# Expert layers: rows gathered by an inverted list, outputs scattered to token order

### Which function is being tuned?

```python
def _L0_ffn_ref(x, router_w, router_b, w1, b1, w2, b2):    # 8 experts, hidden 1024, one per token
    logits = jnp.einsum('bsd,de->bse', x, router_w) + router_b
    top1 = jnp.argmax(jax.nn.softmax(logits, axis=-1), axis=-1)
    out = jnp.zeros_like(x)
    for i in range(E):
        h = jnp.einsum('bsd,df->bsf', x, w1[i]) + b1[i]
        a, g = jnp.split(h, 2, axis=-1)
        y = jnp.einsum('bsh,hd->bsd', a * jax.nn.sigmoid(g), w2[i]) + b2[i]
        out = out + jnp.where((top1 == i)[..., None], y, 0.0)
    return out

def _L1_ffn_ref(x, router_w, gate_proj, up_proj, down_proj):    # 8 experts, hidden 704, two per token
    probs = jax.nn.softmax(jnp.einsum('btd,de->bte', x, router_w), axis=-1)
    routing_weights, routing_idx = jax.lax.top_k(probs, 2)
    routing_weights = routing_weights / jnp.sum(routing_weights, axis=-1, keepdims=True)
    one_hot = jax.nn.one_hot(routing_idx, NUM_EXPERTS, dtype=x.dtype)
    expert_w = jnp.einsum('btke,btk->bte', one_hot, routing_weights)
    dispatched = jnp.einsum('btd,btke->bted', x, one_hot)
    acts = jax.nn.silu(jnp.einsum('bted,edf->btef', dispatched, gate_proj)) * jnp.einsum('bted,edf->btef', dispatched, up_proj)
    return jnp.einsum('bted,bte->btd', jnp.einsum('btef,efd->bted', acts, down_proj), expert_w)

x = x + _L0_ffn_ref(_layernorm(x, axis=-1), ...)
...
x = x + _L1_ffn_ref(_layernorm(x, axis=-1), ...)
```

### Which lines change?

`route_rows`, the middle block and `combine_rows` become one block, and the loop over groups is unrolled. The first eight groups belong to the eight experts in order, and the groups that an expert needs beyond its first come behind them. LayerNorm, transposes and logits go through in eight units of two tiles, and the normalised rows are stored in token order in `h_rows`. In place of the scatter, a list is inverted on TensorE: the one-hot of each slot's place in its group, times the one-hot of its group scaled by token number (in the second layer by the gate's weight too, as three bfloat16 parts), gives for every slot its token, or nothing. Each group gathers its 256 rows of `h_rows` with two indirect DMAs and scatters its outputs with two more to token order in `y_rows`; empty slots go to rows behind the tokens. In the first layer `y_rows` is then read and added to `x`. In the second the outputs are scaled by the gate's weight, `y_rows` begins as a copy of `x`, the scatters add in DRAM, and a DMA from DRAM to DRAM stores the result. `attention_layer`, which nothing called, is deleted.

```diff
-def attention_layer(nc, name, x, consts, w, raws, dh, cross, masked, causal):
...
-def expert_layer(nc, name, x, consts, w, top, hidden, next_loads):
...
+def expert_layer(nc, name, x, consts, w, top, hidden, next_loads, out=None):
...
+    MORE = GROUPS - E
...
+    KT = top * TILES
+    COLS = 2 if top == 1 else 5
...
-        route_rows(nc, name, x, consts, w, top, E, GR, GROUPS, MOST, xs_rows, slot_u, expert_i, weight, first_weights)
...
-            def groups(eng, group):
-
-                group(0, 0, True, True)
-                group(1, 1, False, True)
-                with eng.Fori(1, GROUPS // 2) as i:
-                    for n in range(2):
-                        group(i * 2 + n, n, False, True)
-                group(GROUPS - 1, 0, False, False)
...
-                    pool.dma_start(ys_rows[ds(g * GR, GR), :].rearrange("(t p) n -> p t n", p=P), YS[n][:, :, :])\
-                        .then_inc(s_ys[n], 16)
...
-        combine_rows(nc, name, x, top, ys_rows, slot_u, weight)
-
-
-def route_rows(nc, name, x, consts, w, top, E, GR, GROUPS, MOST, xs_rows, slot_u, expert_i, weight, first_weights):
...
+    h_rows = nc.dram_tensor(f"{name}_h", (ROWS, DM), F32).ap()
+    y_rows = nc.dram_tensor(f"{name}_y", (ROWS + SLOTS, DM), F32).ap()
...
+        HT = [sb(f"HT{n}", [P, DT, SEQ]) for n in range(2)]
+        SG = [HT[n][:, 0, :] for n in range(2)]
+        H = [HT[n][:, 1, :] for n in range(2)]
...
+        HR = [XR[0], XR[1], YS[0], YS[1]]
...
+            def load(g):
+                n = g % 2
+                if g < E:
+                    e = g
+                else:
+                    e = sp.value_load(expert_i[0:1, g - E:g - E + 1], min_val=0, max_val=E - 1)
+                if g >= 2:
+                    sp.wait_ge(s_wul, (g - 1) * NM)
+                    sp.wait_ge(s_wdl, (g - 1) * NM)
...
-            for z in range(ZDMAS):
-                rows = min(ZROWS, SLOTS - z * ZROWS)
-                zv = xs_rows[z * ZROWS:z * ZROWS + rows, :].rearrange("(p r) n -> p (r n)", p=P)
-                sp.dma_start(zv, zeros[:, 0:rows * DM // P]).then_inc(s_zero, 16)
-
-            sp.wait_ge(s_expert, 1)
-            first_weights(sp, s_first)
+            load(0)
+            for u in range(BATCH):
+                sp.wait_ge(s_h, 2 * u + 2)
+                sp.dma_start(h_rows[u * SEQ:(u + 1) * SEQ, :].rearrange("(t p) n -> p t n", p=P), HR[u % 4][:, :, :])\
+                  .then_inc(s_hs[u % 4], 16)
+            load(1)
+            if out is not None:
+                sp.dma_start(y_rows[0:ROWS, :].rearrange("(t p) n -> p t n", p=P), x[:, :, :]).then_inc(s_acc, 16)
+            for g in range(2, GROUPS):
+                if g == E:
+                    sp.wait_ge(s_expert, 1)
+                load(g)
+            load_ahead(sp, next_loads, s_ahead)
+            sp.wait_ge(s_ys[0], stored(GROUPS - 1))
+            sp.wait_ge(s_ys[1], stored(GROUPS - 2))
+            if out is None:
+                sp.wait_ge(s_wul, GROUPS * NM)
+                for q in range(4):
+                    sp.dma_start(got[:, q * 4 * DM:(q + 1) * 4 * DM].rearrange("p (t n) -> p t n", n=DM),
+                                 y_rows[q * 4 * P:(q + 1) * 4 * P, :].rearrange("(t p) n -> p t n", p=P))\
+                      .then_inc(s_got[q], 16)
+            else:
+                flat = out.rearrange("b s n -> (b s) n")
+                for q in range(2):
+                    sp.dma_start(flat[q * ROWS // 2:(q + 1) * ROWS // 2, :], y_rows[q * ROWS // 2:(q + 1) * ROWS // 2, :])\
+                      .then_inc(s_out, 16)
+                sp.wait_ge(s_out, 32)
...
-            for k in range(top):
-                for T in range(TILES):
-                    pool.indirect_dma_start(out=xs_rows, out_offset=bass.IndirectOffsetOnAxis(ap=slot_u[:, k, T:T + 1], axis=0),
-                                            in_=h[:, T, :], in_offset=None).then_inc(s_sc, 16)
-            pool.wait_ge(s_sc, 16 * top * TILES)
+            def gather(g):
+                n = g % 2
+                if g >= 2:
+                    pool.wait_ge(s_xt, g - 1)
+                for t in range(TT):
+                    pool.indirect_dma_start(out=XR[n][:, t, :], out_offset=None, in_=h_rows,
+                                            in_offset=bass.IndirectOffsetOnAxis(ap=from_u[:, t, g:g + 1], axis=0))\
+                        .then_inc(s_xr[n], 16)
+
+            def scatter(g):
+                n = g % 2
+                pool.wait_ge(s_ye, g + 1)
+                for t in range(TT):
+                    where = bass.IndirectOffsetOnAxis(ap=to_u[:, t, g:g + 1], axis=0)
+                    if out is None:
+                        pool.indirect_dma_start(out=y_rows, out_offset=where, in_=YS[n][:, t, :], in_offset=None)\
+                            .then_inc(s_ys[n], 16)
+                    else:
+                        if t == 0 and g > 0:
+                            pool.wait_ge(s_ys[1 - n], stored(g - 1))
+                        pool.indirect_dma_start(out=y_rows, out_offset=where, in_=YS[n][:, t, :], in_offset=None,
+                                                compute_op=ALU.add).then_inc(s_ys[n], 16)
+
+            for u in range(BATCH):
+                a, b = 2 * u, 2 * u + 2
+                pool.wait_ge(s_mom, 2 * u + 2)
+                pool.tensor_tensor(vareps[:, a:b], mv[:, a:b, 1], consts["ln_eps"][:, a:b], ALU.add).then_inc(s_veps, 1)
+                pool.wait_ge(s_veps, u + 1)
+                pool.tensor_tensor(rstd[:, a:b], vareps[:, a:b], consts["mhalf"][:, a:b], ALU.pow).then_inc(s_rstd, 1)
+            pool.wait_ge(s_ing, 1)
+            pool.tensor_tensor(rhs[:, 1, :, :], in_group[:, :, :],
+                               tile_no[:, :, :].rearrange("p k t -> p (k t)").unsqueeze(2).broadcast_to([P, KT, GROUPS]),
+                               ALU.mult).then_inc(s_c1, 1)
+            for n in range(4):
+                pool.wait_ge(s_hs[n], 32)
+            pool.wait_ge(s_go, 1)
+            gather(0)
+            gather(1)
+            if out is not None:
+                pool.wait_ge(s_acc, 16)
+            for g in range(GROUPS):
+                if g > 0:
+                    if g + 1 < GROUPS:
+                        gather(g + 1)
+                    scatter(g - 1)
+            scatter(GROUPS - 1)
...
+            pe.wait_ge(s_c0, 1)
+            pe.wait_ge(s_c1, 1)
+            if top == 2:
+                pe.wait_ge(s_cw, 3)
+            for i in range(KT):
+                pe.wait_ge(s_oh, i + 1)
+                for t in range(TT):
+                    last = pe.matmul(IDX[:, t * CG:(t + 1) * CG], row_hot[i % OHR][:, t * P:(t + 1) * P], rhs[:, :, i, :],
+                                     start=(i == 0 and t == 0), stop=(i == KT - 1), skip_group_check=True)
+                last.then_inc(s_ohf, 1)
...
+            act.wait_ge(s_ing, 1)
+            act.activation(rhs[:, 0, :, :].rearrange("p t g -> p (t g)"), in_group[:, :, :].rearrange("p t g -> p (t g)"),
+                           ACT.Copy, scale=after1[:, :]).then_inc(s_c0, 1)
...
+            def h_of(u):
+                dve.wait_ge(s_rstd, u + 1)
+                if u >= 4:
+                    dve.wait_ge(s_hs[u % 4], 16)
+                    dve.wait_ge(s_tr, u - 3)
+                for t in range(TT):
+                    T = 2 * u + t
+                    dve.tensor_scalar(HR[u % 4][:, t, :], x[:, T, :], mv[:, T, 0:1], rstd[:, T:T + 1], ALU.subtract, ALU.mult)\
+                       .then_inc(s_h, 1)
+
+            for u in range(BATCH):
...
+                for T in (2 * u, 2 * u + 1):
+                    last = dve.bn_stats(stats[:, T, :], x[:, T, :])
+                step(last)
+                for T in (2 * u, 2 * u + 1):
+                    dve.bn_aggr(mv[:, T, :], stats[:, T, :]).then_inc(s_mom, 1)
+                if u >= 1:
+                    h_of(u - 1)
+            dve.wait_ge(s_load, LOADED)
             dve.memset(ones[:, :], 1.0).then_inc(s_const, 1)
-            dve.wait_ge(s_load, LOADED)
+            h_of(BATCH - 1)
...
+            dve.tensor_tensor(place[:, :, :], rk, iota_gr[:, 0:E].unsqueeze(1).broadcast_to([P, TILES, E]), ALU.add)
+            step(dve.tensor_scalar(beyond[:, :, :], rk, float(GR), None, ALU.is_ge))
+            step(dve.tensor_tensor(beyond[:, :, :], beyond[:, :, :], shift[:, :].unsqueeze(1).broadcast_to([P, TILES, E]), ALU.mult))
+            step(dve.tensor_tensor(place[:, :, :], place[:, :, :], beyond[:, :, :], ALU.add))
+            for k in range(top):
+                last = dve.tensor_tensor(picked[:, k, :, :], place[:, :, :], one_hot[:, k, :, :], ALU.mult)
+            step(last)
+            step(dve.reduce_sum(slot_f[:, :], picked[:, :, :, :].rearrange("p k t e -> p (k t) e"), AXX))
+            step(dve.tensor_tensor(reached[:, :, :], slot_f[:, :].unsqueeze(2).broadcast_to([P, KT, GROUPS + 1]),
```

(197 more changed lines are left out.)

1148 lines of the change are left out of this document (184 added, 964 removed), and 5 rows, old and new, of the table USES.

### What did one profiled run look like?

How to read it: one execution, slowest core, us unless ns; L and a number is a source line. 1 busy time by engine, 2 the same in 40 slices (tenths; PEclk the granted TensorE clock), 3 DMA queues, 4 the chain that set the end, 5 groups by cost and what they waited for, 6 DMA issues and landing times. The chain is left out here.

```text
span 2013.2 us, 38936 instructions
## 1 busy us (share of the span) xinstructions
PE 1625.7 (81%) x13584; PEld 1380.7 (69%) x13584; DVE 1230.4 (61%) x3226; ACT 928.6 (46%) x2237; POOL 514.7 (26%) x766
## 2 busy tenths in 40 slices
PE   4999958998629999917999999858885269999970
PEld 4888735664529999916777777646654169999970
DVE  3666646775338888834555555446664158888852
ACT  1222123555227777714455554525553046666640
POOL 1222232220030000035556566422110410000015
PEclk8999967999759999959999999968997579999995
DMA  4000026541256666720000000055532435655623
GB/s 130 1 0 0 1 57 140 125 114 31 81 183 220 217 210 209 249 58 1 1 1 2 1 1 1 2 118 139 124 83 120 150 127 175 210 191 183 214 76 119
DMA packets 119771, 204.50 MB, mean 102 GB/s; under 512 B 14728, under 2 KB 89160, under 8 KB 115528
## 3 DMA queue, kind: packets, MB, share of 16 engines
q1 hardware_dynamic: 112000, 180.33, 29.7%
q0 software_dynamic: 7648, 22.55, 3.1%
HBM read 157.04 MB, written 45.61 MB: 101 GB/s over the span
## 5 line engine op out<-in xcount | busy, mean ns | idle before, releaser
L2866 ACT ACTIVATE a_PR<-a_S,a_negmax 128x128 f32<-128x128 f32 (+1 forms) x256 | 105.8, 425 | 138.2 <-DVE a_negmax L2798 131.9
L2300 ACT ACTIVATE x_PT<-x_T 128x1024 f32<-128x1024 f32 x128 | 130.8, 1022 | 75.6 <-PE x_T L2429 49.1
L1468 PE MATMUL e1m_U<-e1m_XT_lo,e1m_WU_hi 128*128 128x256 f32 (+1 forms) x552 | 162.9, 295 | 1.4 <-DVE e1m_XT_lo L1559 1.4
L1469 PE MATMUL e1m_U<-e1m_XT_hi,e1m_WU_hi 128*128 128x256 f32 (+1 forms) x552 | 156.7, 284 | 0.0
L1470 PE MATMUL e1m_U<-e1m_XT_hi,e1m_WU_lo 128*128 128x256 f32 (+1 forms) x552 | 156.5, 284 | 0.0
L1468 PE MATMUL e0m_U<-e0m_XT_lo,e0m_WU_hi 128*128 128x256 f32 x480 | 137.6, 287 | 1.4 <-DVE e0m_XT_lo L1559 1.4
L2714 POOL TENSOR_TENSOR a_PR<-a_PR,a_rinv 128x128 f32<-128x128 f32 (+1 forms) x256 | 122.8, 506 | 61.9 <-DVE a_rinv L2802 61.9
L1469 PE MATMUL e0m_U<-e0m_XT_hi,e0m_WU_hi 128*128 128x256 f32 x480 | 135.9, 283 | 0.0
L1470 PE MATMUL e0m_U<-e0m_XT_hi,e0m_WU_lo 128*128 128x256 f32 x480 | 135.9, 283 | 0.0
L1551 DVE TENSOR_TENSOR e1m_WU_lo<-e_WU,e1m_WU_hi 128x512 fp32r<-128x512 f32 x138 | 89.2, 647 | 54.0 <-ACT e1m_WU_hi L1516 46.7
L2189 DVE CUSTOM_DVE_ANT_0 x_summed<-x_S,x_maskneg 128x256 f32<-128x256 f32 x256 | 93.2, 420 | 38.4 <-PE x_S L2445 37.8
(11 more groups left out here) (390 smaller groups left out, 5620.5 us busy)
## 6 DMA issues: line engine op xcount, KB each, us to landing
e_WU<-in_L_ffn_w SPq DMA_DIRECT2D x30, 1024.0 KB, 7.8
e_WU<-in_L_ffn_up_proj SPq DMA_DIRECT2D x23, 704.0 KB, 4.3
e_WU<-in_L_ffn_gate_proj SPq DMA_DIRECT2D x23, 704.0 KB, 6.0
e_WD<-in_L_ffn_w SPq DMA_DIRECT2D x15, 1024.0 KB, 10.5
e_WD<-in_L_ffn_down_proj SPq DMA_DIRECT2D x23, 640.0 KB, 7.6
x_k_rows<-x_K SPq DMA_DIRECT2D x16, 512.0 KB, 2.9
x_Ks<-x_k_rows SPq DMA_DIRECT2D x32, 256.0 KB, 4.5
x_q_rows<-x_Q SPq DMA_DIRECT2D x16, 512.0 KB, 2.9
```

Source lines behind the costliest of these rows:

```text
L1468: pe.matmul(out, hi, XT_lo[n][:, kk, :], start=(kk == 0), stop=False)
L1469: pe.matmul(out, hi, XT_hi[n][:, kk, :], start=False, stop=False)
L2300: act.activation(PT[n % RING][:, :, :, :].rearrange("p k t s -> p (k t s)"), T2[:, :], ACT.Exp, scale=SC)\
L2866: act.activation(PR[n % RP][:, c], S[n % 4][:, t * SEQ:t * SEQ + P * (t + 1)], ACT.Exp, bias=negmax[:, n % RS, t:t + 1], scale=1.0, accum_ ...
```

### How long did it take before?

| what | before |
|---|---|
| median of three runs | 2019.51 us (2018.84 to 2031.92) |
| profiled execution, its own time | 2015.07 us |
| its span | 2013.2 us |
| TensorE busy | 1625.7 us (81%) |
| VectorE busy | 1230.4 us (61%) |
| ScalarE busy | 928.6 us (46%) |
| GpSimd busy | 514.7 us (26%) |
| TensorE busy from 620 to 850 us (loop of the first expert layer) | 230.00 of 230.00 us |
| TensorE busy from 1660 to 1950 us (loop of the second) | 290.00 of 290.00 us |
| TensorE busy from 1580 to 1640 us (end of the second routing) | 10.38 of 60.00 us |
| TensorE busy from 1950 to 2013 us (end of the program) | 1.11 of 63.00 us |

### What was expected?

TensorE was taken to bound the group loops, with savings where it waits: 31 and 44 us around the second loop, 24 and 14 around the first, less about 2 for clearing; 2019.5 - 111 = 1908 us, range 1878 to 1938.

### Did it help?

Run time went down by 5.5%.

The changed kernel took 1912.74 us as the median of four runs (1906.92 to 1917.18), against 2021.96 us for the kernel before. The ratio is 0.945, with a 95% interval of 0.9406 to 0.9494: 109 us less. The profiled execution has a span of 1905.0 us, 108.2 less than that of before.

What follows compares the result with a forecast made beforehand.

Steps and rivals of the forecast that it cites:

- The loops: Inside the group loops: TensorE sets the pace, busy 230.00 of 230 us; matmuls, weight splits and number of groups stay unchanged.
- Its rival: Second loop: accumulating scatters over 9 us apiece make groups over 18 us instead of 14, about 2025 us; chance slower 0.03.
- The end of the program: Behind the second loop: two accumulating scatters and a DRAM-to-DRAM copy replace 53 us plus 8, about 44 us saved.
- scatters and waits: End of program: two accumulating scatters, 5 us; with the 11 us copy and the waits between, 17 us.
- the copy from DRAM to DRAM: End of program: stores the result in 11 us, an estimate from the 8 us after the old store.
- The second routing: Ahead of the second loop: 86 us become about 55, so 31 saved; about 40 were the scatter's issue.
- The list of rows: Second routing: one-hot rows, comparisons, small matmuls, products and list arithmetic add about 18 us, estimated from VectorE operations.
- The eight units of LayerNorm, transposes and logits: Second routing: running these as a pipeline of eight units was taken to save some 6 us.
- The first routing: Ahead of the first loop: list half as long and one product narrow, so about 24 us saved.
- The first combining: Behind the first loop: plain reads of 2 MB replace 16 gathers in a 33 us stretch, 14 us saved.
- one more clearing: One more clearing of semaphores was to cost about 2 us.

### Why was the prediction right on the time, and where its steps were not?

**The cause.** The kernel lost 109 us because GpSimd no longer issues 96 indirect DMAs one after the other while TensorE waits. Before, 16 and 32 scatters stood ahead of the two loops and as many gathers behind them, most of them 1.25 to 1.27 us apart. Now four gathers are issued ahead of each loop, of which TensorE waits for two, and two scatters behind it; the rest are issued while TensorE multiplies. With the gathers behind both loops put back, in a block of their own as before, the kernel took 1977.59 us against 1912.74. With the scatter ahead of the second loop alone put back it took 1934.78 us, and that routing (the work ahead of a loop that picks experts and brings the rows into their order) took 85.8 us instead of 56.3. The two profiled stages behind the loops grew by 62 us in the one run, and the routing by 29.5 in the other, of 111 us in the four stages. The first layer's routing was not run with its scatter, so for its 18.0 us the cause is argued: its 16 scatters were 1.26 us apart too, but weights were loaded beside them, with the DMA engines busy throughout (share 1.00 from 562.89 to 583), and those loads were moved as well.

The Trainium skill, "Perfetto Trace Analysis", section "DMA Optimizations", tells of descriptor generation as the bottleneck where the issuing engine looks busy with slices; the trace agrees: each of the 32 scatters ahead of the second loop took 0.96 us of GpSimd (the first 1.08) and a gap of 0.30 us followed, and in the 40 us from 1580.66 TensorE was busy for 0.00 us and the DMA engines had a mean busy share of 0.56. The Trainium skill, "DMA: Bandwidth & Descriptors", in its section "Anatomy of one DMA — SWDGE (gpsimd) path", gives a fixed cost of about 2.0 us for one DMA and puts most of it down to the receipt of the write, with descriptor generation a small part. The trace agrees with the size, as these 32 scatters landed 2.4 us after their issue in the median; how those divide, no run here shows. For the row another part adds up: the next was issued after 1.26 us without waiting for that, so 40 us passed from the first to the last, and the busy time and gap of GpSimd account for all of it.

**The loops.** The prediction held that TensorE sets their pace and the new gathers and scatters hide behind it. That holds: in the second loop TensorE was busy for 287.39 of the 288 us from 1601 to 1889. Its rival, accumulating scatters of over 9 us apiece that hold up the groups, did not come about, though by a smaller margin than the end of the program suggests: the 46 of them landed 3.8 to 8.5 us after their issue (median 7.2), and the two of a group overlap, so they fit into the 13.70 us of a group. The last pair, with nothing beside it, was issued within 3.4 us and the next DMA, which waits for both, was issued 5.6 us after the first began.

**The end of the program** was forecast to save 44 us and saved 45.5: scatters and waits take 6.8 us and the copy from DRAM to DRAM 9.4, where the prediction put 6 and 11. Two thirds of the saving is token order, as plain reads can replace gathers, and a third the add in DRAM: with the add left out and two planes read and added on VectorE the kernel took 1928.14 us, and its end 31.5 us.

**The second routing** was forecast to save 31 us and saved 29.8, by two errors that cancel. From the slots or the list to the low part of the first rows, where the loop begins, it was 50.2 us and is 7.3, about the 43 us less that the forecast implies. The list of rows, made by a one-hot product on TensorE in place of the scatter, costs 14.5 us more than the slots did (25.3 us from the logits to the list, 10.8 to the slots), not 18. The eight units of LayerNorm, transposes and logits were to save 6 us and save 1.4 (23.7 us from the statistics to the logits, 25.1 before).

**The first routing** is the step that failed by most: 24 us forecast, 18.0 measured. Scatter, block boundary and load fell from 31.2 to 7.9 us, and the list cost 6.0 us. The prediction gives no parts for its 24 us; if the pipeline's 6 us are among them as in the second layer, they are what is missing, for 0.6 came: 28.1 us from the statistics to the logits before, 27.5 after. The step that failed is thus the overlap in eight units: the prediction took it to save some 6 us without a working, and did not ask how long TensorE, which has the same transposes and logits to do, would take for them. The view of stretches of the changed kernel, from statistics to logits in the second layer and the first (busy us of each engine, granted clock, DMA share, GB/s):

```profile
core 0: us, PE busy (x) PEld busy (x) DVE busy (x) ACT busy (x) POOL busy (x), PEclk, DMA share, GB/s
...
1514.70:1538.40 23.70, 20.14 (x96) 19.67 (x96) 14.38 (x60) 6.06 (x9) 7.74 (x16) 0.50 0.81 249
...
530.80:558.30 27.50, 20.31 (x96) 19.75 (x96) 14.30 (x59) 4.78 (x8) 7.74 (x16) 0.51 0.81 259
```

The same stretches of the kernel before:

```profile
1543.88:1568.99 25.11, 14.43 (x96) 14.22 (x96) 11.98 (x50) 5.55 (x9) 4.90 (x3) 0.64 0.60 245
...
524.22:552.30 28.08, 17.41 (x96) 17.31 (x96) 11.97 (x50) 4.57 (x8) 4.89 (x3) 0.60 0.36 144
```

TensorE is now busy for 20 us of either stretch, and the same 96 instructions took it 14.43 and 17.41 us before: of what the overlap could give, 5.7 and 2.9 us went to a slower TensorE, an estimate from these busy times. In the second layer its granted clock is now 0.50 throughout, the lower of its two levels (1.2 GHz); it fell there after TensorE had been busy for 4.14 of the 9 us from 1500 to 1509, at the end of the cross attention. Before, with the 32 transposes in one row ahead of the logits, the clock was 0.50 when they began and 0.97 from 1559.75 to 1564.5. Why it does not rise in the units was not tried. At this clock a unit takes TensorE 2.45 us and eight take 19.6, and the first begins 2.9 us after the statistics, so 23.7 is about the floor of this form. The first layer misses even that floor by 3.8 us. Timeline of the changed kernel: SyncE issues group 0's biases ahead of the first rows' store, and VectorE waits for a buffer of rows.

```profile
534.14 4.21 SPq L791 DMA_DIRECT2D e_B<-in_L_ffn_b  x1
...
538.87 0.97 SPq L799 DMA_DIRECT2D e_h<-e_XR  x2
...
545.68 0.73 DVE L1045 TENSOR_SCALAR e_XR<-x,e_mv,e_rstd 128x256 f32<-128x256 f32 x2 [6.41 <-issue]
```

The four buffers of rows are free again only when their stores to DRAM have landed, and the stores stand in SyncE's queue behind the weights and biases of group 0, one of which took 4.21 us to issue. That is not the usual time of this transfer of biases, which took 0.35 us in the median of its 15 issues; here it stood right behind 3 MB of weights. The stores themselves were no slower: the first buffer was taken again 6.8 us after its store was issued, and 7.2 us in the second layer, where nothing held the queue so long. With group 0's weights and biases moved behind the first four stores the stretch took 23.7 us in the first layer too, and its routing 47.1 us instead of 50.9.

**The first combining** was forecast to save 14 us and saved 17.8. It starts 5.0 us after the last outputs, where the gathers of before started 7.3 after them (867.66 against 860.39), the plain reads and adds take 9.8 us, and the clearing of semaphores that stood behind it, 2.0 us, has moved ahead of the layer. That clearing and a second one, ahead of the second layer, add 3.5 us between the last residual add and the statistics of the two layers. With the 2.0 us taken off, one more clearing costs about 1.5 us net, where 2 were forecast.

**Not forecast:** 3.7 us in the second loop. Its groups take 13.70 us instead of 13.87, by the starts of their output copies. The traces place it between a down product and the next up product: in the three groups from 1667 to 1709 us before, two starts of TensorE there lie 0.18 to 0.22 us apart, where 0.12 is usual, and the groups after lack this step; what it comes from was not tried. The first loop's groups take 17.56 us in both kernels.

That the whole came out at 109 us, where 111 were forecast, is in part luck: 6 us too few ahead of the first loop and 1 ahead of the second stand against 4 more behind the first loop, 1.5 more at the end and the 3.7 of the second loop, and the layers ahead of the first expert layer, which nobody changed, took 5 us longer in the profiled execution.

### What carries over to other kernels?

Count the indirect DMAs that an engine issues while the busiest engine waits, times the interval at which they start; moving them into a loop that another engine bounds was worth most of that product here (96 of them at about 1.26 us are 121 us, and 109 us were saved, with all that was added in their place), and even an index list that costs 14.5 us more to make was cheap against 40 us of issue. For outputs, scattering in the final order during the loop did most here (30 us of 45.5 at the end), and adding in DRAM the rest. When stages are turned into a pipeline, size the gain by the engine that is busy longest in it, allow for a lower clock of TensorE than in the unpipelined form (0.50 here against 0.64), and look at what else stands in the queue that frees its buffers.

### What did the runs show of the hardware that was not expected?

An indirect DMA of 128 rows of 1 KB that adds in DRAM kept GpSimd busy for 1.55 to 1.64 us (median 1.58), the same one without the add for 0.97 to 1.12 (median 1.00), both with 0.30 us to the next. A transfer of biases that took SyncE's queue 0.35 us in the median held it for 4.21 us when it stood right behind 3 MB of weights, each megabyte of which had taken 0.43 to 0.47. The copy of 2 MB from DRAM to DRAM took 9.4 us from its issue to the end of the program, 1.5 us more than the store from SBUF before.
